# Values product of a causal attention in one piece of 512 columns instead of two halves

## The chip, the cores and the metric

The kernel runs on one core of a Trainium2 chip. The time is the device time of one execution of the whole program, in microseconds (us). Three executions of the kernel before were timed, and one further execution was recorded by the hardware profiler; all rows below are of that one.

The engines are named as the profile names them: PE (TensorE, matrix products; PEld is its loading of weights), DVE (VectorE), ACT (ScalarE), POOL (GpSimd), SP (SyncE, which issues the transfers here). Each engine takes its instructions strictly in the order in which the program gives them, and waits on semaphores that other engines raise.

## The reference

Two layers, each a causal attention of 16 heads of 16 dimensions over 2048 tokens of 256 features, between feed-forward stages. Only the attention matters here. Cut to that, in the first layer:

```python
attn = jnp.einsum('bhqd,bhkd->bhqk', q, k) / math.sqrt(HEAD_DIM)
attn = attn + alibi_bias(seq_len, N_HEADS)[None] + causal_mask(seq_len)[None, None]
attn = jax.nn.softmax(attn, axis=-1)
y = jnp.einsum('bhqk,bhkd->bhqd', attn, v)
```

The second layer has rotary positions in the place of the bias, and the same softmax and product with the values. All of it is in float32.

## The kernel before

The program is a sequence of phases: feed-forward, attention (layer 0), feed-forward, weights, feed-forward, attention (layer 1), feed-forward. `attention_phase` is called once for each layer, and the change lies in it alone.

**Blocks and units.** An attention phase goes through 16 *blocks* (`STEPS`): 4 blocks of 512 queries (`qb` = 0 to 3), and for each of them 4 groups of 4 heads (`hg`). Block (qb, hg) has 4·(qb+1) *units*, one for each tile of 128 keys that its queries may see. So there are 4·(4+8+12+16) = 160 units in a layer. The first four units of a block (u = 0 to 3) lie on the diagonal: of their 512 query columns only 512, 384, 256 and 128 are computed. All later units have 512 columns.

**What a unit does.**
- Scores (S, line 1004): for each of its 4 heads the product of keys and queries into one bank of PSUM, where PE's results stand. Heads go in pairs: the two heads of a pair lie on the two halves of the array's rows, so both run at once. This text calls the four scores of a unit S0 to S3; S0 and S1 are the first pair, S2 and S3 the second. On the diagonal two short products with a constant (line 1002) put the mask in first.
- Exponentials (line 1153): ACT turns each score into a probability in SBUF (`probs`, 3 buffers, each of one unit).
- Values (V, line 1025): PE multiplies the probabilities of all 4 heads with the values, the 4 heads side by side on four column groups of the array, and adds into one bank (`OB`) over all the units of a block.

**The three score banks.** Scores go round a ring of `SB` = 3 banks. Score number i uses bank i mod 3 and so waits until the exponential of score i − 3 has been made (line 1000). In a unit, S3 thus waits for the exponential of S0 of the same unit.

**Maxima.** Before a block is started, the exact row maxima of its scores are needed. PE computes the same products once more with queries and keys exchanged (M, line 984, two heads at a time, mask products in line 981), into a ring of two slots of two banks each, and DVE takes the maxima (line 1077). When the maxima of a block are complete, DVE finishes them, PE transposes them (R, line 1035, `maxima_rows`), ACT copies them (line 1142), and a transfer puts them into rows of the queries. R takes a slot of the same ring as M.

**The order on PE.** It is written out by *places*: unit un has the places 2·un and 2·un + 1. At a place PE issues one pair of scores, then the M products that fall due (`due`: the next block's maxima, spread evenly over the places), now and then R or the transposes of a finished block (O, line 1044, `output`), and last one half of the V of an earlier unit: the half number (p − LAG) with LAG = 3, so unit un − 1's first half stands at the end of unit un's second place and its second half at the end of the following place. `pv_halves` cuts the V columns into two halves where there are more than 256 of them; 256 or fewer are done at once at the first of the two places, and the second place has no V. ACT and DVE follow the same places. `copy_out` (line 1160) copies the finished bank `OB` once the last V of a block is done (`pv`), and the first V of the next block waits for it (`ose`).

A *slot* in this text is the time from one unit's S0 to the next unit's S0.

Of the kernel before, what the change touches and what calls it, by code (L numbers as in the profile page):

```python
# [28 lines left out]
P = 128  # L29
# [3 lines left out]
BLK = 512  # L33
NB = TOK // BLK
TPB = BLK // P
# [9 lines left out]
VW = 32  # L45
# [16 lines left out]
def named(g, nc, prefix, names):  # L62

    sems = [nc.alloc_semaphore(name=f"{prefix}_{n}") for n in names.split()]
    g.sems += sems
    return namedtuple("Semaphores", names)(*sems)
# [781 lines left out]
def attention_phase(nc, g, name, a, qx):  # L848
# [7 lines left out]
    with ExitStack() as ctx:  # L856
        s = named(g, nc, name, names)

        def sb(n, shape, dt):
            return ctx.enter_context(nc.sbuf_tensor(f"{name}_{n}", shape, dt))  # L860

        mrow = XROW + g.bias_rows
        PB = 3
        qt = sb("qt", [P, NPAIR, BLK], F32R)
        vg = sb("vg", [P, NT, HG * VW], F32)
        pr = sb("probs", [P, PB, HG, BLK], F32)
# [7 lines left out]
        vl = [s.vl0, s.vl1, s.vl2, s.vl3]  # L874
        SB, OB = 3, 7
# [10 lines left out]
        LAG, LEAD = 3, 4  # L886
# [3 lines left out]
        def where(unit):  # L890

            st = max(i for i in range(NS) if first[i] <= unit)
            return st, unit - first[st]
# [12 lines left out]
        def due(p):  # L906

            for st in range(NS):
                end = maxima_place(st)
                if p < end:  # L910
                    begin = maxima_place(st - 1)
                    return mbase[st] + -(-(mbase[st + 1] - mbase[st]) * (p - begin) // (end - begin))
            return mbase[NS]

        def max_item(k):

            st = max(i for i in range(NS) if mbase[i] <= k)
            qb = STEPS[st][0]
            p, rest = divmod(k - mbase[st], TPB * (qb + 1))
            t, c = divmod(rest, qb + 1)  # L920
            return st, qb, p, t, c, BLK if c < qb else (t + 1) * P

        def rows_of(h):

            return slice(h % 2 * HALF, h % 2 * HALF + g.krows)

        def key_tile(st, u):
            qb = STEPS[st][0]
            return (TPB * qb + u, u * P) if u < TPB else (u - TPB, 0)

        def v_slot(st, kt):

            qb, hg = STEPS[st]
            return hg if qb == 0 else kt // TPB

        def v_loads(st, j):

            qb, hg = STEPS[st]
            return 1 if qb == 0 else 2 + NG * (qb - max(1, j)) + hg

        def pv_halves(off):
            w = BLK - off
            return [(off, off + w // 2), (off + w // 2, BLK)] if w > 2 * P else [(off, BLK), None]

        def slot_bank(r):
            return SB + 2 * (r % 2)

# [2 lines left out]
        @block.tensor  # L950
        def _(e):
            free = [None, None]
            ring = 0
            read = 0

            def open_slot():

                if free[ring % 2] is not None:
                    e.wait_ge(*free[ring % 2])
                return slot_bank(ring)  # L960

            def close_slot(sem, value):
                nonlocal ring
                free[ring % 2] = (sem, value)
                ring += 1

            def max_products(k):
                nonlocal read
                st, qb, p, t, c, w = max_item(k)
                hg = STEPS[st][1]  # L970
                if k == mbase[st]:
                    if qb == 0:
                        e.wait_ge(s.qrest if hg else s.ql, QLOAD)
                    else:
                        e.wait_ge(s.ql, QLOAD * (NG * (qb - 1) + hg + 2))
                bank = open_slot()
                pair = hg * HG // 2 + p
                for x in range(2):
                    half = slice(x * HALF, (x + 1) * HALF)
                    for m in range(2 if c == qb else 0):  # L980
                        e.matmul(g.ps[:, bank + x, w - P:w], g.tri[half, (2 + m) * P:(3 + m) * P],  # L981
                                 g.tri[half, m * P:(m + 1) * P], start=m == 0, stop=False, skip_group_check=True)
                for x in range(2):
                    e.matmul(g.ps[:, bank + x, 0:w], qt[rows_of(x), pair, t * P:(t + 1) * P],  # L984
                             g.kt[rows_of(x), pair, c * BLK:c * BLK + w], start=c < qb, stop=True,
                             skip_group_check=c == qb).then_inc(s.amm, 1)
                read += 1
                close_slot(s.mx, read)

            def scores(un, half):  # L990
                st, u = where(un)
                kt, off = key_tile(st, u)
                hp = STEPS[st][1] * HG // 2 + half
                if u == 0 and half == 0:
                    e.wait_ge(s.cdma, 32 * (st + 1))
                for x in range(2):
                    i = 4 * un + 2 * half + x
                    rows = slice(x * HALF, (x + 1) * HALF)
                    if i >= SB:
                        e.wait_ge(s.ex, i - SB + 1)  # L1000
                    for c in range(2 if u < TPB else 0):
                        e.matmul(g.ps[:, i % SB, off:off + P], g.tri[rows, c * P:(c + 1) * P],  # L1002
                                 g.tri[rows, (2 + c) * P:(3 + c) * P], start=c == 0, stop=False, skip_group_check=True)
                    e.matmul(g.ps[:, i % SB, off:BLK], g.kt[rows_of(x), hp, kt * P:(kt + 1) * P],  # L1004
                             qt[rows_of(x), hp, off:BLK], start=u >= TPB, stop=True,
                             skip_group_check=u < TPB).then_inc(s.st, 1)

            def values(un, half):
                st, u = where(un)
                kt, off = key_tile(st, u)  # L1010
                tiles = first[st + 1] - first[st]
                cols = pv_halves(off)[half]
                if half == 0:
                    j = v_slot(st, kt)
                    e.wait_ge(s.ex, 4 * un + 4)
                    if u % TPB == 0:
                        e.wait_ge(vl[j], 16 * v_loads(st, j))
                    if u == 0 and st:
                        e.wait_ge(s.ose, st)
                if cols is None:  # L1020
                    return
                lo, hi = cols
                kv = v_slot(st, kt) * TPB + kt % TPB
                for h in range(HG):
                    ins = e.matmul(g.ps[h * VW:(h + 1) * VW, OB, lo:hi], vg[:, kv, h * VW:(h + 1) * VW],  # L1025
                                   pr[:, un % PB, h, lo:hi], start=u == 0 and half == 0, stop=u == tiles - 1,
                                   skip_group_check=True)
                if hi == BLK:
                    ins.then_inc(s.pv, 1)

            def maxima_rows(st):
                e.wait_ge(s.cfin, st + 1)
                psb = g.ps[:, open_slot(), :].bitcast(BF16)
                for t in range(TPB):
                    ins = e.transpose(psb[0:MROWS * HG, t * P:(t + 1) * P], crow[:, t, :], g.identb[:, :])  # L1035
                ins.then_inc(s.ct, 1)
                close_slot(s.ctc, st + 1)

            def output(st):
                nonlocal read  # L1040
                e.wait_ge(s.ose, st + 1)
                bank = open_slot()
                for t in range(TPB):
                    ins = e.transpose(g.ps[:, bank, t * P:(t + 1) * P], osb[:, t * P:(t + 1) * P], g.ident[:, :])  # L1044
                ins.then_inc(s.ot, 1)
                read += 1
                close_slot(s.mx, read)

            for k in range(due(0)):
                max_products(k)  # L1050
            maxima_rows(0)
            for p in range(PLACES):
                if p < 2 * UNITS:
                    scores(p // 2, p % 2)
                for k in range(due(p), due(p + 1)):
                    max_products(k)
                for st in range(1, NS):
                    if p == row_place(st):
                        maxima_rows(st)
                for st in range(NS - 1):  # L1060
                    if p == out_place(st):
                        output(st)
                if p >= LAG:
                    values((p - LAG) // 2, (p - LAG) % 2)
            output(NS - 1)

        @block.vector
# [389 lines left out]
```

## Time and profile before

| | us |
|---|---|
| three runs | 1997.28, 2001.26, 2012.34 |
| their median | 2001.26 |
| the profiled execution's own time | 1982.62 |
| its span, first to last instruction | 1980.8 |
| busy in it: PE / DVE / ACT | 1613.5 / 1307.1 / 947.0 |

The span is divided by the phases in time: layer 0's attention lies at about 325 to 772 us, layer 1's at about 1278 to 1762 us. PE is busy for most of both, but the ends of matrix products in the trace are modelled, so the distances between the *starts* of PE's groups are what tells its pace. The granted TensorE clock is 1.00 where it is 2.4 GHz and 0.50 where it is 1.2 GHz; in a stretch that has both, the mean stands there. A PE product of float32 operands, as V is, leaves two records for each instruction, so one V of four heads shows as x8.

### The profile page before, as it was taken

Reading aid. Unit: us, or ns where it says so; the run is one execution under the profiler, and the core shown is the slowest. Engines: PE = TensorE matmul, PEld = TensorE weight load, DVE = VectorE, ACT = ScalarE, POOL = GpSimd, SP = SyncE. Lnnn points to the kernel's source line nnn. Section 1 sums busy time; section 2 is a strip of 40 time slices with the busy share of each in tenths; the row PEclk is TensorE's granted clock in tenths of the full one; section 3 lists DMA queues with packets and bytes.
Section 4 is the critical chain, followed back from the end, with each engine's and each line's share of the span. In section 5 each row is a group of like instructions: output and inputs, shape, how many; then the busy total and the mean of one; then the engine's idle time right before and its main releaser. Section 6 shows DMA issues by size and latency. Waiting matters only on the chain. (4 is left out here: it accounts for less than half of the span.)

```text
span 1980.8 us, 33210 instructions
## 1 busy us (share of the span) xinstructions
PE 1613.5 (81%) x13356; PEld 1009.9 (51%) x13356; DVE 1307.1 (66%) x1987; ACT 947.0 (48%) x1883; POOL 261.8 (13%) x195
## 2 busy tenths in 40 slices
PE   1687626899999999786898585499999999998896
PEld 0476514444444445676677564254444444456785
DVE  7665405878889861565699552366678888614897
ACT  3343212466767786444343111135557667862342
POOL 5333000000000000232143221000000000000243
PEclk9998866899999999898899787567689989998998
DMA  5000992111111010100000179401011110100000
GB/s 183 22 1 9 193 210 72 43 48 43 39 48 38 23 29 7 43 0 22 32 1 0 27 183 199 81 27 41 26 46 40 38 37 23 30 5 1 1 21 22
DMA packets 79716, 96.78 MB, mean 49 GB/s; under 512 B 6565, under 2 KB 54309, under 8 KB 77734
## 3 DMA queue, kind: packets, MB, share of 16 engines
q1 hardware_dynamic: 79574, 94.80, 18.9%
q8 instruction: 100, 1.64, 0.4%
q14 instruction: 42, 0.34, 0.1%
HBM read 66.72 MB, written 30.54 MB: 49 GB/s over the span
## 5 line engine op out<-in xcount | busy, mean ns | idle before, releaser
L1077 DVE TENSOR_REDUCE l_att_maxima<-psum 128x2 f32<-128x1024 f32 (+3 forms) x640 | 666.2, 1064 | 241.0 <-PE psum L984 233.5
L1153 ACT ACTIVATE l_att_probs<-psum 128x512 f32<-128x512 f32 (+3 forms) x1280 | 605.8, 531 | 281.9 <-PE psum L1004 259.8
L1025 PE MATMUL psum<-l_att_probs,l_att_vg 128*32 128x256 f32 (+2 forms) x4608 | 378.3, 402 | 1.3 <-ACT l_att_o L1160 0.7
L1004 PE MATMUL psum<-l_att_qt,l_kt 51*128 51x512 f32 (+6 forms) x1280 | 337.2, 479 | 7.5 <-ACT l_att_probs L1153 7.5
L984 PE MATMUL psum<-l_kt,l_att_qt 59*128 59x512 f32 (+7 forms) x1280 | 298.3, 445 | 10.7 <-DVE l_att_maxima L1077 9.2
L1004 PEld LDWEIGHTS psum<-l_att_qt,l_kt 59*128 59x128 f32 (+1 forms) x1280 | 146.5, 198 | 171.2 <-ACT l_att_probs L1153 148.8
L136 POOL TENSOR_TENSOR rstd<-var,mhalf 128x4 f32<-128x4 f32 x24 | 24.3, 1012 | 1320.1 <-DVE var L115 1320.1
L1025 PEld LDWEIGHTS psum<-l_att_probs,l_att_vg 128*32 128x32 f32 x4608 | 94.9, 111 | 153.8 <-issue 102.0
L981 PE MATMUL psum<-tri 64*128 64x128 bf16 x1024 | 93.5, 250 | 93.9 <-DMA l_att_qt<-qx_alibi 43.2
L984 PEld LDWEIGHTS psum<-l_kt,l_att_qt 59*128 59x128 f32 (+1 forms) x1280 | 147.1, 213 | 27.9 <-DVE l_att_maxima L1077 26.6
L981 PEld LDWEIGHTS psum<-tri 64*128 64x128 bf16 x1024 | 37.2, 106 | 135.8 <-DMA l_att_qt<-qx_alibi 43.9
L1002 PE MATMUL psum<-tri 64*128 64x128 bf16 x1024 | 84.0, 233 | 7.4 <-DMA l_att_qt<-l_att_ct 7.2
L1002 PEld LDWEIGHTS psum<-tri 64*128 64x128 bf16 x1024 | 33.8, 96 | 109.7 <-ACT l_att_probs L1153 65.6
L1142 ACT ACTIVATE l_att_ct<-psum 12x512 fp32r<-12x512 bf16 x32 | 18.7, 585 | 122.7 <-PE psum L1035 122.3
L696 PE MATMUL psum<-l_qkv_xh,l_wqkv_h 128*128 128x512 f32 x96 | 45.8, 477 | 30.1 <-DVE l_qkv_xl L156 22.1
L1109 DVE RECIPROCAL l_att_rinv<-psum 128x16 f32<-128x16 f32 x32 | 8.0, 250 | 90.5 <-PE psum L1044 90.5
L579 POOL TENSOR_TENSOR ffn1a_hl<-ffn1a_abs,ffn1a_hh 128x512 fp32r<-128x512 f32 x32 | 51.7, 1645 | 84.5 <-ACT ffn1a_hh L437 84.5
L579 POOL TENSOR_TENSOR ffn1b_hl<-ffn1b_abs,ffn1b_hh 128x512 fp32r<-128x512 f32 x32 | 51.7, 1644 | 84.6 <-ACT ffn1b_hh L437 84.6
L360 PE MATMUL psum<-ffn0b_xh,w_ternary 128*128 128x512 f32 x128 | 53.2, 416 | 9.2 <-DVE ffn0b_h L484 7.8
L360 PE MATMUL psum<-ffn0a_xh,w_ternary 128*128 128x512 f32 x128 | 53.2, 416 | 9.2 <-DVE ffn0a_h L484 7.8
L360 PE MATMUL psum<-ffn1b_xh,wgu_h 128*128 128x512 f32 x128 | 51.3, 401 | 3.9 <-DVE ffn1b_xl L156 2.8
L360 PE MATMUL psum<-ffn1a_xh,wgu_h 128*128 128x512 f32 x128 | 51.3, 401 | 3.9 <-DVE ffn1a_xl L156 2.8
(196 smaller groups left out, 2893.3 us busy)
## 6 DMA issues: line engine op xcount, KB each, us to landing
l_att_vg<-v_scratch SPq DMA_DIRECT2D x80, 256.0 KB, 2.9
qk_scratch<-l_qkv_parts SPq DMA_DIRECT2D x32, 512.0 KB, 12.2
l_kt<-qk_scratch SPq DMA_DIRECT2D x48, 256.0 KB, 9.0
l_att_qt<-qk_scratch SPq DMA_DIRECT2D x156, 64.0 KB
v_scratch<-l_qkv_vst SPq DMA_DIRECT2D x8, 1024.0 KB, 14.3
l_att_qt<-qk_scratch SPq DMA_DIRECT2D x12, 192.0 KB
set_raw<-in_w_gu SPq DMA_DIRECT2D x2, 1024.0 KB, 7.6
x_resident<-in_x SPq DMA_DIRECT2D x1, 2048.0 KB, 15.4
```

Of the source, the lines that this page charges most:

```text
L136: e.tensor_tensor(g.rstd[:, :], g.var[:, :], g.mhalf[:, :], ALU.pow).then_inc(s.rstd, 1)
L360: ins = e.matmul(g.ps[:, slots[c] + half, :], w_up[w][:, k, col:col + P], xp[x][:, k, :], start=k == 0 and q == 0, stop=k == KD - 1 and q ...
L579: e.tensor_tensor(hl[:, c // GCH, c % GCH, :], hs[:, c // GCH, c % GCH, :], hh[:, c // GCH, c % GCH, :].bitcast(F32), ALU.subtract).then_i ...
L696: ins = e.matmul(g.ps[:, bank, :], wq[w][:, k, col:col + P], xp[x][:, k, :], start=k == 0 and q == 0, stop=k == KD - 1 and q == len(terms) ...
L981: e.matmul(g.ps[:, bank + x, w - P:w], g.tri[half, (2 + m) * P:(3 + m) * P], g.tri[half, m * P:(m + 1) * P], start=m == 0, stop=False, ski ...
L984: e.matmul(g.ps[:, bank + x, 0:w], qt[rows_of(x), pair, t * P:(t + 1) * P], g.kt[rows_of(x), pair, c * BLK:c * BLK + w], start=c < qb, sto ...
L1002: e.matmul(g.ps[:, i % SB, off:off + P], g.tri[rows, c * P:(c + 1) * P], g.tri[rows, (2 + c) * P:(3 + c) * P], start=c == 0, stop=False, s ...
L1004: e.matmul(g.ps[:, i % SB, off:BLK], g.kt[rows_of(x), hp, kt * P:(kt + 1) * P], qt[rows_of(x), hp, off:BLK], start=u >= TPB, stop=True, sk ...
L1025: ins = e.matmul(g.ps[h * VW:(h + 1) * VW, OB, lo:hi], vg[:, kv, h * VW:(h + 1) * VW], pr[:, un % PB, h, lo:hi], start=u == 0 and half == ...
L1077: e.tensor_reduce(mp[:, 2 * p:2 * p + 2, t, c], g.ps[:, bank:bank + 2, 0:w], AX.X, ALU.max).then_inc(s.mx, 1)
L1142: e.activation(ctt[:, :], psb[0:MROWS * HG, 0:BLK], ACT.Copy).then_inc(s.ctc, 1)
L1153: e.activation(pr[:, un % PB, h, off:BLK], g.ps[:, i % SB, off:BLK], ACT.Exp, scale=HD ** -0.5).then_inc(s.ex, 1)
```

## The change

V of a unit is issued in one piece of all its columns (512, 384, 256 or 128), at the place where the first half stood; the second half's place has no V. `pv_halves` goes away. The waits in front of V stay the same ones. `SB`, `LAG`, the units, the maxima and the programs of ACT, DVE and SP are as before.

```diff
-            def values(un, half):
+            def values(un):
                 st, u = where(un)
                 kt, off = key_tile(st, u)
                 tiles = first[st + 1] - first[st]
-                cols = pv_halves(off)[half]
-                if half == 0:
-                    j = v_slot(st, kt)
-                    e.wait_ge(s.ex, 4 * un + 4)
...
-                if cols is None:
-                    return
-                lo, hi = cols
-                kv = v_slot(st, kt) * TPB + kt % TPB
+                j = v_slot(st, kt)
+                e.wait_ge(s.ex, 4 * un + 4)
...
+                kv = j * TPB + kt % TPB
                 for h in range(HG):
-                    ins = e.matmul(g.ps[h * VW:(h + 1) * VW, OB, lo:hi], vg[:, kv, h * VW:(h + 1) * VW],
-                                   pr[:, un % PB, h, lo:hi], start=u == 0 and half == 0, stop=u == tiles - 1,
-                                   skip_group_check=True)
-                if hi == BLK:
-                    ins.then_inc(s.pv, 1)
+                    ins = e.matmul(g.ps[h * VW:(h + 1) * VW, OB, off:BLK], vg[:, kv, h * VW:(h + 1) * VW],
+                                   pr[:, un % PB, h, off:BLK], start=u == 0, stop=u == tiles - 1, skip_group_check=True)
+                ins.then_inc(s.pv, 1)
...
-                if p >= LAG:
-                    values((p - LAG) // 2, (p - LAG) % 2)
+                if p >= LAG and (p - LAG) % 2 == 0:
+                    values((p - LAG) // 2)
```

Two places show what moves. The first is PE in the middle of a block, in layer 0, where units have full width. S is `psum<-l_att_qt,l_kt`, M is `psum<-l_kt,l_att_qt` with its masks from `tri`, V has the widths 32x256 and 32x512. Before:

```order
L1004 MATMUL psum<-l_att_qt,l_kt 128x512 x2
L984 MATMUL psum<-l_kt,l_att_qt 128x512 x2
L1025 MATMUL psum<-l_att_probs,l_att_vg 32x256 x4
L1004 MATMUL psum<-l_att_qt,l_kt 128x512 x2
L981 MATMUL psum<-tri 128x128 x4
L984 MATMUL psum<-l_kt,l_att_qt 128x512 x2
L1025 MATMUL psum<-l_att_probs,l_att_vg 32x256 x4
```

With the change (its lines are numbered a little lower: 1000 is S, 977 and 980 are M, 1016 is V):

```order
L1000 MATMUL psum<-l_att_qt,l_kt 128x512 x2
L980 MATMUL psum<-l_kt,l_att_qt 128x512 x2
L1000 MATMUL psum<-l_att_qt,l_kt 128x512 x2
L977 MATMUL psum<-tri 128x128 x4
L980 MATMUL psum<-l_kt,l_att_qt 128x512 x2
L1016 MATMUL psum<-l_att_probs,l_att_vg 32x512 x4
```

The V group between the two pairs of scores is gone; between the first pair and the second only M is left, and all of V stands behind the second M.

The second place is PE at the start of a block in layer 0, from the second place of unit 1 to the transposes of the block before (O). Before:

```order
L981 MATMUL psum<-tri 128x128 x4
L984 MATMUL psum<-l_kt,l_att_qt 128x512 x2
L1025 MATMUL psum<-l_att_probs,l_att_vg 32x256 x4
L1002 MATMUL psum<-tri 128x128 x2
L1004 MATMUL psum<-l_att_qt,l_kt 128x256
L1002 MATMUL psum<-tri 128x128 x2
L1004 MATMUL psum<-l_att_qt,l_kt 128x256
L984 MATMUL psum<-l_kt,l_att_qt 128x512 x4
L1044 MATMUL psum<-consts,l_att_o 128x128 x4
L1025 MATMUL psum<-l_att_probs,l_att_vg 32x256 x4
```

With the change:

```order
L977 MATMUL psum<-tri 128x128 x4
L980 MATMUL psum<-l_kt,l_att_qt 128x512 x2
L1016 MATMUL psum<-l_att_probs,l_att_vg 32x512 x4
L998 MATMUL psum<-tri 128x128 x2
L1000 MATMUL psum<-l_att_qt,l_kt 128x256
L998 MATMUL psum<-tri 128x128 x2
L1000 MATMUL psum<-l_att_qt,l_kt 128x256
L980 MATMUL psum<-l_kt,l_att_qt 128x512 x4
L1033 MATMUL psum<-consts,l_att_o 128x128 x4
```

The first V of the block, which waits for the copy of the bank `OB`, is now whole and stands ahead of unit 2; behind O there is none any more.

## Rows read from the trace of the kernel before

**Rows 1.** The page's first line.

```profile
span 1980.8 us, 33210 instructions
```

**Rows 2.** Stretches (from:to, length; busy per engine, granted clock, DMA): attention, layers 0, 1.

```profile
325.00:772.00 447.00, 420.18 (x4598) 192.24 (x4598) 341.54 (x404) 315.90 (x667) 0.00 (x0) 0.96 0.13 36
1278.00:1762.00 484.00, 461.06 (x4598) 208.30 (x4596) 342.44 (x404) 316.20 (x667) 0.00 (x0) 0.86 0.11 32
```

**Rows 3.** PE in order of time (start, length, line), full slot, layer 1.

```profile
1662.34 0.49 PE L1004 MATMUL psum<-l_att_qt,l_kt 51*128 51x512 f32 x2
...
1663.00 0.64 PE L1025 MATMUL psum<-l_att_probs,l_att_vg 128*32 128x256 f32 x8
1663.57 0.50 PE L1004 MATMUL psum<-l_att_qt,l_kt 51*128 51x512 f32 x2
...
1664.81 0.50 PE L1004 MATMUL psum<-l_att_qt,l_kt 51*128 51x512 f32 x2
```

**Rows 4.** PE in order of time, units 4 and 5 of a block, layer 1.

```profile
1508.92 0.42 PE L1025 MATMUL psum<-l_att_probs,l_att_vg 128*32 128x128 f32 x8
1509.28 0.50 PE L1004 MATMUL psum<-l_att_qt,l_kt 51*128 51x512 f32 x2
...
1509.85 0.39 PE L1004 MATMUL psum<-l_att_qt,l_kt 51*128 51x512 f32 x1
1510.46 0.49 PE L1004 MATMUL psum<-l_att_qt,l_kt 51*128 51x512 f32 x1 [0.21 <-ACT l_att_probs L1153]
...
1511.11 0.64 PE L1025 MATMUL psum<-l_att_probs,l_att_vg 128*32 128x256 f32 x8
1511.68 0.50 PE L1004 MATMUL psum<-l_att_qt,l_kt 51*128 51x512 f32 x2
```

**Rows 5.** ACT in the same stretch.

```profile
1509.81 2.07 ACT L1153 ACTIVATE l_att_probs<-psum 128x512 f32<-128x512 f32 x4 [0.19 <-PE psum L1004]
```

**Rows 6.** PE's waits in layer 0 (waiter, releaser: total us, times, longest).

```profile
PE psum L1035 <- DVE l_att_maxima L1077: 6.9, 9, 0.9
PE psum L981 <- DVE l_att_maxima L1077: 6.2, 11, 1.4
PE psum L1004 <- ACT l_att_probs L1153: 3.8, 16, 0.5
```

**Rows 7.** PE in order of time, V of 192 columns.

```profile
1505.36 0.53 PE L1025 MATMUL psum<-l_att_probs,l_att_vg 128*32 128x192 f32 x8
1505.83 0.28 PE L1002 MATMUL psum<-tri 64*128 64x128 bf16 x3
```

**Rows 8.** PE in order of time in the last block, which has no M.

```profile
1743.72 0.50 PE L1004 MATMUL psum<-l_att_qt,l_kt 51*128 51x512 f32 x2
1744.15 0.64 PE L1025 MATMUL psum<-l_att_probs,l_att_vg 128*32 128x256 f32 x8
...
1745.91 0.49 PE L1004 MATMUL psum<-l_att_qt,l_kt 51*128 51x512 f32 x2
```

**Rows 9.** PE in order of time, unit 0 of the first block of qb = 1.

```profile
382.26 0.48 PE L1004 MATMUL psum<-l_att_qt,l_kt 59*128 59x512 f32 x2
...
383.52 0.47 PE L1004 MATMUL psum<-l_att_qt,l_kt 59*128 59x512 f32 x1
```

**Rows 10.** PE and ACT, unit 1 of a block: S0, and the copy of `OB`.

```profile
407.92 0.43 PE L1004 MATMUL psum<-l_att_qt,l_kt 59*128 59x384 f32 x2
...
409.22 0.60 ACT L1160 ACTIVATE l_att_o<-psum 128x512 f32<-128x512 f32 x1
```

**Rows 11.** Stretch as in rows 2: block (2, 3), layer 0.

```profile
579.44:615.39 35.95, 33.08 (x358) 14.53 (x359) 33.09 (x37) 24.25 (x51) 0.00 (x0) 1.00 0.13 38
```

**Rows 12.** PE in order of time at half the clock, layer 0.

```profile
398.67 0.79 PE L1004 MATMUL psum<-l_att_qt,l_kt 59*128 59x512 f32 x2
...
399.82 1.08 PE L1025 MATMUL psum<-l_att_probs,l_att_vg 128*32 128x256 f32 x8
400.83 0.79 PE L1004 MATMUL psum<-l_att_qt,l_kt 59*128 59x512 f32 x2
```

More of the change, by code:

```diff
@@ L939, in v_loads @@
             return 1 if qb == 0 else 2 + NG * (qb - max(1, j)) + hg
-        def pv_halves(off):
-            w = BLK - off
-            return [(off, off + w // 2), (off + w // 2, BLK)] if w > 2 * P else [(off, BLK), None]
         def slot_bank(r):
@@ L1011, in values @@
                 tiles = first[st + 1] - first[st]
-                cols = pv_halves(off)[half]
-                if half == 0:
-                    j = v_slot(st, kt)
-                    e.wait_ge(s.ex, 4 * un + 4)
[L1016 to L1019, printed above, removed]
-                if cols is None:
-                    return
-                lo, hi = cols
-                kv = v_slot(st, kt) * TPB + kt % TPB
-                for h in range(HG):
-                    ins = e.matmul(g.ps[h * VW:(h + 1) * VW, OB, lo:hi], vg[:, kv, h * VW:(h + 1) * VW],
-                                   pr[:, un % PB, h, lo:hi], start=u == 0 and half == 0, stop=u == tiles - 1,
-                                   skip_group_check=True)
-                if hi == BLK:
-                    ins.then_inc(s.pv, 1)
+                j = v_slot(st, kt)
+                e.wait_ge(s.ex, 4 * un + 4)
+                if u % TPB == 0:
+                    e.wait_ge(vl[j], 16 * v_loads(st, j))
+                if u == 0 and st:
+                    e.wait_ge(s.ose, st)
+                kv = j * TPB + kt % TPB
+                for h in range(HG):
+                    ins = e.matmul(g.ps[h * VW:(h + 1) * VW, OB, off:BLK], vg[:, kv, h * VW:(h + 1) * VW],
+                                   pr[:, un % PB, h, off:BLK], start=u == 0, stop=u == tiles - 1, skip_group_check=True)
+                ins.then_inc(s.pv, 1)
             def maxima_rows(st):
```

## The prediction

> **What bounds the kernel now.** I read the stretches first: the two attention phases last 447 and 484 us [rows 2] of the span of 1980.8 us [rows 1], and the change touches nothing else. PE is busy for 94% and 95% of them, DVE and ACT for some 70%, so PE's pace is the first suspect. Its timeline shows what one unit costs: from S0 to the next unit's S0 there are 1664.81 − 1662.34 = 2.47 us [rows 3], two equal places of 1.23 to 1.24 us, each with a pair of scores, an M and half a V. Nothing in that stretch waits: PE goes from group to group, and V takes 1663.57 − 1663.00 = 0.57 us of each place [rows 3].
>
> That is not the whole story. In the middle of the same block stands one place where a V is missing, because the tile before it had at most 256 columns and was done at once. There [rows 4] the unit's S2 follows the M at once (1509.85), but S3 starts only at 1510.46, released by an exponential. The list of waits has this 16 times in layer 0 [rows 6], once for each of its 16 blocks. What the reader is to see: S3 needs the bank of S0, so it comes no sooner than S0's product, its exponential and the semaphores between them allow: 1510.46 − 1509.28 = **1.18 us** after S0 [rows 4]. Its parts are S0 until the exponential starts (1509.81 − 1509.28 = 0.53 us), the exponential and the way back; four exponentials in a row take 2.07 us [rows 5], so ACT is not busy all the time, it is late by latency. In a full unit S3 is issued 1.23 us after S0 [rows 3]: the half V between the pairs covers this chain with 0.05 us to spare. The change takes that cover away in every unit.
>
> **The change, part by part.** A unit with the change is S0 S1, M, S2 S3, M, whole V, as the order shows.
>
> *The whole V.* V of 128, 192 and 256 columns takes 0.36 (1509.28 − 1508.92) [rows 4], 0.47 [rows 7] and 0.57 us [rows 3] up to the next score. That is 0.107 us for each 64 columns, and 0.14 us that a group costs whatever its width. So 512 columns take 0.57 + 4·0.107 = 1.00 us in place of 1.14: 0.14 us saved, in 128 units of a layer (the 160 without two diagonal tiles of each block). 512 columns are not in the trace; the bounds are 0.9 (if the slope falls) and 1.14 us (nothing saved). I take 1.00, as three points lie on one line.
>
> Of this cost the Trainium skill (TensorE: Matmul & The Clock Gate, Back-to-back issue gap) has another account: a warm product costs its columns and 2.5 ns. By that, merging two groups of eight records saves 0.02 us and a whole V takes 1.12 us. The three widths speak for 0.14 us per group.
>
> *A full unit with M (u ≥ 5).* S3 at 1.18 us; from S3 to V 1511.11 − 1510.46 = 0.65 us [rows 4]; V 1.00 us. Sum **2.83 us against 2.47**, +0.36: the 0.14 us saved are paid, and a hole of about 0.5 us comes. The same number comes from unit 5 itself, which has the pattern of the change with a V of 256: 1511.68 − 1509.28 = 2.40 us [rows 4], and 0.43 more for the missing 256 columns. There are 56 such units in a layer: 3 in each of two blocks of qb = 1; 7, 7, 3 and 4 in qb = 2; 11, 11 and 7 in qb = 3. 56·0.36 = 20.2 us. Two things come off. M's mask products, in about a third of the places, lie in the hole where they fall in the first place: 20·0.07, some 1.5 us. And R, which waits for a slot because DVE is behind (6.9 us in 9 waits [rows 6]), finds DVE less pressed when units are longer; I take half of it, 3.5 us, between none and all. Left: **15 us**.
>
> *Full units without M* (4 in block (3, 2), 11 in (3, 3), when no maxima are left to make). Now 1745.91 − 1743.72 = 2.19 us. New: S3 at 1.18, to V 0.43 (1744.15 − 1743.72) [rows 8], V 1.00: 2.61, +0.42. 15·0.42 = **6.3 us**.
>
> *The first five units of a block.* Unit 0 has masks, before as after: S3 comes at 383.52 − 382.26 = 1.26 us [rows 9] in place of 1.18, and the unit loses what a full one loses, about 0.35. In unit 1 the whole V waits for the copy of `OB`, which ACT starts 409.22 − 407.92 = 1.30 us after S0 and ends 0.60 later, at 1.90 [rows 10]; with V of 1.00 that is over 2.9 us, again 0.4 more than two places of 1.24. Units 2 and 3 get rid of half a V of 256 and one of 192 columns (0.57 and 0.47). In unit 2 the next M needs a slot that DVE holds by then, which takes it back; in unit 3 I leave 0.35 of it. Unit 4 has V of 128 columns, as now. Net +0.4 us, between 0 and +0.8, for 12 blocks: **5 us**.
>
> *Crowded units.* When qb is about to grow, the next block has more maxima than the places of this one, and DVE is what ends last: 33.09 us of 35.95 in block (2, 3) [rows 11]. There the hole costs nothing as long as DVE is behind. 20 units, and the 16 of qb = 0, which wait for maxima and their transfer: +0.05 on the first, **1 us**, between 0 and 5.
>
> *Order and other engines.* No DMA and nothing of ACT, DVE, POOL or SP changes. The whole V raises `pv` a place earlier than its second half did, so what waits for it (probability buffers, the copy of `OB`, the loads of values) is not later in PE's order. The new place of V queues the next unit's S0 behind S3's wait: that is the cost above.
>
> *Half clock.* The granted clock is 0.96 in layer 0, but 0.86 in layer 1 [rows 2]. At 1.2 GHz a place takes 400.83 − 398.67 = 2.16 us [rows 12], a unit 4.32. There S0 takes 0.79 instead of 0.50 us, so S3 comes at about 1.48; to V about 1.15 (399.82 − 398.67); V of 512 is 1.01 + 0.85 = 1.86: 4.49, +0.17 only, as slower products cover more of the exponential. A mean of 0.86 over 484 us is 0.28·484 = 135 us at half clock, some 30 units of 4.32 us; I take half of them for full units past the diagonal: −15·0.19 = −3 us.
>
> **Sum.** 15 + 6.3 + 5 + 1 = 27 us for a layer, twice, less 3: **+51 us**, from 1982.6 to about 2033 us for the profiled execution. The three runs' median, 2001.26, is 18.6 us above that execution, which the trace does not explain; I carry it over as it is: **2050 us**, 2.4% slower. (About 1%, 20 us, is what a measurement of this kernel tells from no change.)
>
> **The rivals.**
> 1. *PE is all that binds, and the hole closes.* Then only the saving is left: 2·128·0.14 = 36 us, 1965 us, faster. It decides at one point: S0's exponential has to be over when PE reaches S3, 0.6 us after S0 in the new order, where its score alone takes 0.5. For it: PE's 94%, and ACT's spare time. Against it: the sixteen waits. 5%.
> 2. *Other waits give the time back.* PE waits for DVE for 6.9 + 6.2 us in two of its lines in layer 0 [rows 6]. If all of that, and the like of it in layer 1, went, and the diagonal units cost nothing, 2·(6.9 − 3.5 + 6.2 + 5) = 29 us come off: 2021 us, just within 1%. 10%.
> 3. *The clock falls.* PE with holes does less in a given time, and layer 1 ran at 0.86 already [rows 2]. If a third of its full units with M or without (some 20) went to half clock, at 4.49 instead of 2.83 us, 33 us come on top: 2083 us. Against it: in rows 4 the clock held where the hole stands now. 12%.
> 4. *Merging saves nothing.* A whole V of 2·0.57 = 1.14 us adds 0.14 us in the 56 + 15 + 24 units of a layer where V ends the chain: 2·95·0.14 = 27 us, 2077 us. The three widths speak against it. 5%. The 2.5 ns of the Trainium skill would give nearly this, 2073 us.
>
> My forecast has 68%. That the change does not do what it says is no rival: the order shows V whole.
>
> **Range and chances.** The forecast's own bounds (R 0 to 6.9, first units 0 to 0.8, crowded 0 to 5 in each layer, runs that start from 1997 to 2012) give 2022 to 2075; rival 4 and half of rival 3 lie in the upper part, rival 2 at the lower end. I give 2018 to 2088. Slower by over 1%: forecast, rivals 3 and 4, 85%; within 1%: rival 2, 10%; faster: rival 1, 5%.
>
> **What the profile would show.** Right: V of 512 columns in about 1.00 us; S3 0.6 us behind S2 in nearly every full unit, with PE's waits for the exponentials counted in the hundreds instead of 16 a layer; a slot of 2.83 us, 2.6 without M; R's waits shorter. Wrong: S3 right behind S2 and slots of 2.33 us; or V far from 1.00 us; or the granted clock of layer 1 well under 0.86, by which the time would be past 2080 us.

## The result, and the profile after

| | kernel before | with the change |
|---|---|---|
| median of four runs each, us | 1999.27 | 2053.49 |
| lowest to highest, us | 1980.77 to 2012.34 | 2040.95 to 2063.55 |
| profiled execution's own time, us | 1982.62 | 2053.92 |
| its span, us | 1980.8 | 2052.1 |

The ratio is 1.03, 95% interval 1.0201 to 1.0399: slower. A second measurement of the same two kernels gave 2052.59 against 1987.99 us, ratio 1.0357 [1.0247, 1.0468]. A ratio leaves out executions that are over 1.5% slower than the fastest of their kernel, so it is not quite the quotient of the medians.

From the page of the changed kernel, two groups of instructions (busy time, mean ns of one, and the idle time before them with what ended it).

```profile
L1000 PE MATMUL psum<-l_att_qt,l_kt 51*128 51x512 f32 (+6 forms) x1280 | 407.1, 472 | 34.9 <-ACT l_att_probs L1142 34.3
...
L1016 PE MATMUL psum<-l_att_probs,l_att_vg 128*32 128x512 f32 (+3 forms) x2560 | 330.4, 591 | 2.5 <-ACT l_att_o L1149 1.1
```

V is busy for 330.4 us in place of 378.3, but the scores now stand behind 34.9 us of idle time, 7.5 before, nearly all of it ended by exponentials.

Where those waits are: PE in order of time, one full unit of layer 0 with the change (start, length, line; in brackets the idle time ahead of it and its releaser). It answers to [rows 3, 4].

```profile
647.76 0.50 PE L1000 MATMUL psum<-l_att_qt,l_kt 59*128 59x512 f32 x2
648.09 0.40 PE L980 MATMUL psum<-l_kt,l_att_qt 59*128 59x512 f32 x2
648.32 0.39 PE L1000 MATMUL psum<-l_att_qt,l_kt 59*128 59x512 f32 x1
648.94 0.49 PE L1000 MATMUL psum<-l_att_qt,l_kt 59*128 59x512 f32 x1 [0.22 <-ACT l_att_probs L1142]
648.94 0.73 PE L980 MATMUL psum<-l_kt,l_att_qt 59*128 59x512 f32 x2
649.59 1.07 PE L1016 MATMUL psum<-l_att_probs,l_att_vg 128*32 128x512 f32 x8
650.59 0.50 PE L1000 MATMUL psum<-l_att_qt,l_kt 59*128 59x512 f32 x2
```

The slot is 650.59 − 647.76 = 2.83 us. S3 starts 648.94 − 647.76 = 1.18 us after S0, V 0.65 us later, and V takes 1.00 us up to the next score. The hole between S2 and S3 is 0.62 us from start to start, of which the trace calls only 0.22 us a wait, because M's modelled end reaches into it. ACT in the same stretch, which answers to [rows 5]:

```profile
648.29 2.06 ACT L1142 ACTIVATE l_att_probs<-psum 128x512 f32<-128x512 f32 x4 [0.78 <-PE psum L1000]
```

ACT works 2.06 us and then waits 0.78 us for PE: each of the two waits for the other once in a unit. PE's waits in layer 0 (total us, times, longest), for [rows 6]:

```profile
PE psum L1000 <- ACT l_att_probs L1142: 16.7, 65, 0.5
PE psum L977 <- DVE l_att_maxima L1066: 11.0, 22, 1.5
...
PE psum L1024 <- DVE l_att_maxima L1066: 4.5, 9, 1.0
```

S waits for exponentials 65 times in place of 16 (69 in layer 1), and R for DVE 4.5 us in place of 6.9.

Stretches of the changed kernel (from:to, length; busy per engine; granted clock; DMA): the attention phases, as [rows 2], and the last block, (3, 3), of each layer.

```profile
323.94:806.04 482.10, 434.86 (x3592) 192.56 (x3588) 339.90 (x404) 307.87 (x668) 0.00 (x0) 0.96 0.12 34
1316.76:1830.69 513.93, 471.21 (x3591) 205.30 (x3587) 340.33 (x404) 308.48 (x668) 0.00 (x0) 0.87 0.11 30
...
767.30:806.53 39.23, 33.17 (x224) 11.66 (x227) 0.68 (x2) 30.18 (x64) 0.00 (x0) 1.00 0.03 8
...
1778.08:1831.49 53.41, 49.28 (x224) 15.11 (x226) 0.68 (x2) 30.58 (x64) 0.00 (x0) 0.63 0.02 6
```

The same block in layer 0 of the kernel before:

```profile
738.35:772.82 34.47, 33.65 (x336) 14.26 (x339) 0.68 (x2) 31.01 (x66) 0.00 (x0) 1.00 0.03 9
```

With the change it takes 39.23 us in layer 0 and 53.41 in layer 1; before, it took 34.47 in both. The clock column tells the two apart: 1.00, and 0.63 as the mean of a block that falls to 1.2 GHz. PE in that block of layer 1, as it falls, for [rows 8, 10, 12]:

```profile
1782.80 1.07 PE L1016 MATMUL psum<-l_att_probs,l_att_vg 128*32 128x512 f32 x8 [0.45 <-ACT l_att_o L1149]
...
1787.63 0.73 PE L1000 MATMUL psum<-l_att_qt,l_kt 51*128 51x512 f32 x3
1788.81 0.50 PE L1000 MATMUL psum<-l_att_qt,l_kt 51*128 51x512 f32 x1 [0.45 <-ACT l_att_probs L1142]
...
1794.82 1.93 PE L1016 MATMUL psum<-l_att_probs,l_att_vg 128*32 128x512 f32 x8
1796.68 1.22 PE L1000 MATMUL psum<-l_att_qt,l_kt 51*128 51x512 f32 x3
1798.16 0.79 PE L1000 MATMUL psum<-l_att_qt,l_kt 51*128 51x512 f32 x1 [0.26 <-ACT l_att_probs L1142]
1798.88 1.93 PE L1016 MATMUL psum<-l_att_probs,l_att_vg 128*32 128x512 f32 x8
```

The first V of the block waits for the copy of `OB`, as foreseen. At full clock S3 stands 1.18 us after S0 (1787.63, 1788.81). At half clock it is 1.48 us (1796.68, 1798.16), and the slot, V to V, is 1798.88 − 1794.82 = 4.06 us in place of the 2.60 of the same units in layer 0.

**Where the 71.3 us between the two spans are.** By blocks, from the first score to the end of the last one, in us:

| stretch | layer 0 | layer 1 |
|---|---|---|
| qb = 0 and 1 | +10.2 | −4.4 |
| qb = 2 | +7.0 | +2.5 |
| (3, 0) to (3, 2) | +12.9 | +13.0 |
| (3, 3) | +4.8 | +18.9 |
| attention phase | +34.9 | +30.0 |

Of the rest, 6.4 us, 5.0 lie between the two phases (505.2 us before, 510.2 after), in code that the change doesn't touch. The rows from qb = 2 to (3, 3) of layer 0, and (3, 0) to (3, 2) of layer 1 ran at full clock in both kernels; there the change costs what it costs by its order. The other cells also hold the half clock, which comes and goes: in the blocks of qb = 0 and 1 it took some 32 us before and 41 after in layer 0, 109 and 86 in layer 1; in qb = 2 of layer 1, 25 and 10.

### The profile page after: what moved, and what is told of

Read it like the earlier page. It is cut to its first block and busy times, and to the rows that moved or that the text cites. A ratio compares the mean times of both kernels' runs of the same rounds, so it can differ in the third digit from the quotient of the medians.

```text
span 2052.1 us, 29114 instructions
## 1 busy us (share of the span) xinstructions
PE 1647.5 (80%) x11308; PEld 1014.2 (49%) x11308; DVE 1303.2 (64%) x1987; ACT 930.5 (45%) x1883; POOL 261.7 (13%) x195
## 5 line engine op out<-in xcount | busy, mean ns | idle before, releaser
L1142 ACT ACTIVATE l_att_probs<-psum 128x512 f32<-128x512 f32 (+3 forms) x1280 | 594.4, 536 | 370.7 <-PE psum L1000 365.8
L1000 PE MATMUL psum<-l_att_qt,l_kt 51*128 51x512 f32 (+6 forms) x1280 | 407.1, 472 | 34.9 <-ACT l_att_probs L1142 34.3
L980 PE MATMUL psum<-l_kt,l_att_qt 59*128 59x512 f32 (+7 forms) x1280 | 344.7, 443 | 17.0 <-DVE l_att_maxima L1066 16.3
L1016 PE MATMUL psum<-l_att_probs,l_att_vg 128*32 128x512 f32 (+3 forms) x2560 | 330.4, 591 | 2.5 <-ACT l_att_o L1149 1.1
L1000 PEld LDWEIGHTS psum<-l_att_qt,l_kt 59*128 59x128 f32 (+1 forms) x1280 | 179.2, 201 | 274.2 <-ACT l_att_probs L1142 216.9
L977 PE MATMUL psum<-tri 64*128 64x128 bf16 x1024 | 116.1, 246 | 106.6 <-DMA l_att_qt<-qx_alibi 44.5
L980 PEld LDWEIGHTS psum<-l_kt,l_att_qt 59*128 59x128 f32 (+1 forms) x1280 | 170.6, 210 | 31.5 <-DVE l_att_maxima L1066 29.4
L977 PEld LDWEIGHTS psum<-tri 64*128 64x128 bf16 x1024 | 46.1, 103 | 146.4 <-DMA l_att_qt<-qx_alibi 45.2
L998 PEld LDWEIGHTS psum<-tri 64*128 64x128 bf16 x1024 | 41.0, 97 | 138.8 <-ACT l_att_probs L1142 68.0
L998 PE MATMUL psum<-tri 64*128 64x128 bf16 x1024 | 101.2, 231 | 9.0 <-DMA l_att_qt<-l_att_ct 7.2
L1016 PEld LDWEIGHTS psum<-l_att_probs,l_att_vg 128*32 128x32 f32 x2560 | 52.9, 111 | 83.9 <-ACT l_att_probs L1142 54.7
L1131 ACT ACTIVATE l_att_ct<-psum 12x512 fp32r<-12x512 bf16 x32 | 18.6, 581 | 118.9 <-PE psum L1024 118.8
```

The lines of the kernel that those rows point to most:

```text
L1016: ins = e.matmul(g.ps[h * VW:(h + 1) * VW, OB, off:BLK], vg[:, kv, h * VW:(h + 1) * VW], pr[:, un % PB, h, off:BLK], start=u == 0, stop=u ...
L1142: e.activation(pr[:, un % PB, h, off:BLK], g.ps[:, i % SB, off:BLK], ACT.Exp, scale=HD ** -0.5).then_inc(s.ex, 1)
```

## The experiments

The theory: the whole V takes the cover from the way S0, exponential, bank free (1.18 us), and three banks leave PE waiting there. Rivals: V itself is dearer or cheaper in one piece; PE or DVE would bind anyway; the clock makes the difference. Each kernel was timed in rounds with the kernel before on the same chip; the ratio is to that one.

**Moving without merging** (edit of the kernel before):

```diff
-                if p >= LAG:
-                    values((p - LAG) // 2, (p - LAG) % 2)
+                if p >= LAG and (p - LAG) % 2 == 0:
+                    values((p - LAG) // 2, 0)
+                    values((p - LAG) // 2, 1)
```

> V stays in two halves of 256 columns, but both stand behind the second M: the move without the merge. Theory (the ring of three banks: S3 waits for S0's exponential and nothing covers it): the hole is there as with the change, S3 1.18 us after S0, and two V groups in a row take 1.00 us plus 0 to 0.14, so a full unit takes 2.83 to 2.97 us and the kernel about 2050 to 2085 us. Rival (the whole piece of 512 columns is what costs): with halves the unit is back at about 2.47 us and the kernel at 2000 us.

Measured: 2047.86 us against 1990.46, ratio 1.0272 [1.0213, 1.0331]. PE in one full unit of it:

```profile
724.23 0.50 PE L1004 MATMUL psum<-l_att_qt,l_kt 59*128 59x512 f32 x2
...
725.41 0.50 PE L1004 MATMUL psum<-l_att_qt,l_kt 59*128 59x512 f32 x1 [0.22 <-ACT l_att_probs L1154]
...
726.07 1.07 PE L1025 MATMUL psum<-l_att_probs,l_att_vg 128*32 128x256 f32 x16
727.07 0.50 PE L1004 MATMUL psum<-l_att_qt,l_kt 59*128 59x512 f32 x2
```

The slot is 2.84 us and S3 comes at 1.18: the move alone makes the whole loss. Two halves back to back (x16) take 727.07 − 726.07 = 1.00 us, as the single piece does. So the 0.14 us that the prediction read as the price of a group are paid when PE goes over from scores and maxima to V and back, once for each stretch of V, however many groups lie in it. The Trainium skill (TensorE: Matmul & The Clock Gate, Back-to-back issue gap) has 2.5 ns beside the columns for a warm product; groups that stand together bear out that it is little: merging two saves some 0.005 us here (0.996 against 1.001 us, the medians of 45 full units of the change and 44 of this run at full clock), against the 0.02 us that the prediction estimated from that figure. On the going over the same skill (TensorEngine Tiling (Array Packing), Key Properties) says that a change of the tiling mode drains TensorE. S and M lie on two row halves and V on four column groups, so the 0.14 us may be that drain; no run here shows it apart.

**V between the two pairs, in one piece** (edit of the changed kernel):

```diff
-                if p >= LAG and (p - LAG) % 2 == 0:
+                if p > LAG and (p - LAG) % 2:
                     values((p - LAG) // 2)
```

> V whole, but behind the first pair of scores and its M, between the pairs, where the second half stood. Theory: the same ring bites one pair later. S2 S3, M, S0 S1 now follow each other without a V, so S1 waits for the exponential of S2 of the unit before, 1.18 us after S2; a full unit again takes 2.83 us, the kernel about 2050 us, and PE's waits for exponentials have the same number with S1 as the waiter. Rival (V stood too late in its unit, and the late place is what costs): the unit falls to 2.33 us (2.47 less one group's 0.14), the kernel to about 1965 us.

Measured: 2075.55 against 1990.46, ratio 1.0374 [1.0294, 1.0454]. PE in order of time:

```profile
660.55 0.51 PE L1000 MATMUL psum<-l_att_qt,l_kt 59*128 59x512 f32 x2
...
661.13 0.39 PE L1000 MATMUL psum<-l_att_qt,l_kt 59*128 59x512 f32 x1
661.74 0.49 PE L1000 MATMUL psum<-l_att_qt,l_kt 59*128 59x512 f32 x1 [0.22 <-ACT l_att_probs L1142]
```

After V come S2 and S3 (660.55); of the next unit S0 goes at once and S1 waits, 661.74 − 660.55 = 1.19 us after S2, whose bank it needs. The hole is the same, one pair further on, as expected. The time was missed by 25 us: the last block stood at half clock in both layers (54.36 and 54.30 us), the blocks of qb = 2 were at it for 66 us in place of 10, and units with R took 4.14 us in place of 3.47.

**All maxima into the hole** (one line more in the changed kernel's `due`, so that both places' M stand between the pairs):

```diff
         def due(p):
+            p += p % 2
```

> As the change, but both M of a unit stand between the pairs of scores, none behind the second pair. Theory: the second M moves out of the chain into the hole; S3 still 1.18 us after S0, then V 0.43 us later as in units without M, V 1.00: 2.61 us for a full unit in place of 2.83; 56 units a layer give about 24 us, kernel about 2030 us, more or less 10 for crowded units, where three M in one place wait for DVE. Rival (PE's work is the bound): moving M changes nothing, 2.83 us and 2053 us.

Measured: 2069.3 against 1990.46, ratio 1.0367 [1.0301, 1.0433]. PE in a full unit, then its waits in layer 0:

```profile
642.83 0.50 PE L1001 MATMUL psum<-l_att_qt,l_kt 59*128 59x512 f32 x2
...
645.44 0.50 PE L1001 MATMUL psum<-l_att_qt,l_kt 59*128 59x512 f32 x2
```

```profile
PE psum L981 <- DVE l_att_maxima L1067: 16.7, 21, 1.9
PE psum L978 <- DVE l_att_maxima L1067: 14.8, 20, 1.8
PE psum L1034 <- DVE l_att_maxima L1067: 13.5, 13, 1.2
PE psum L1025 <- DVE l_att_maxima L1067: 8.6, 11, 1.1
```

The full slot is 2.61 us, as expected, and still the kernel is no faster than the change, where 2030 us were expected. Two M in a row find the two slots of their ring in use: these four waits for DVE come to 53.6 us, against 27.0 of the same four lines in the change (M 8.3, its masks 11.0, O 3.2, R 4.5). Layer 0 shows both sides: block (3, 0) takes 44.56 us in place of 45.82, the crowded (2, 3) 42.70 in place of 37.60, in part at half clock. A full hole pays only where what fills it finds its buffers free.

**V inside the first pair** (edit of the changed kernel; the call at the end of the place goes, but for the last two units):

```diff
                 for x in range(2):
+                    if x and not half and un >= 2:
+                        values(un - 2)
```

> V whole, put between the two scores of a first pair: S0, V, S1, M, S2 S3, M. Theory: every score is now over 1.18 us behind the one whose bank it takes, so the hole is gone and PE's waits for exponentials nearly vanish; what is lost is that S0 and S1 no longer run at once. PE's own work by the starts in the trace: S0 to V 0.43, V 1.00, S1 with its M 0.34, 0.24 to S2, 0.34 to M, 0.24 to the next S0, or about 2.6 us a full unit; kernel 2010 to 2030 us. Rival (a whole V is too long an item wherever it stands): 2.83 us or more, 2053 us or more.

Measured: 2052.86 against 1990.46, ratio 1.0271 [1.0198, 1.0345]. A stretch at full clock, then two units of (3, 2) that have no M:

```profile
662.20 0.50 PE L1002 MATMUL psum<-l_att_qt,l_kt 59*128 59x512 f32 x1
...
663.38 0.50 PE L1002 MATMUL psum<-l_att_qt,l_kt 59*128 59x512 f32 x1
663.81 1.06 PE L1018 MATMUL psum<-l_att_probs,l_att_vg 128*32 128x512 f32 x8
...
763.55 0.73 PE L1002 MATMUL psum<-l_att_qt,l_kt 59*128 59x512 f32 x3
764.73 0.50 PE L1002 MATMUL psum<-l_att_qt,l_kt 59*128 59x512 f32 x1 [0.45 <-ACT l_att_probs L1144]
765.16 1.06 PE L1018 MATMUL psum<-l_att_probs,l_att_vg 128*32 128x512 f32 x8
```

I had expected that here no score waits for a bank. That was wrong. S1 stands behind V (662.20), the next unit's S0 takes the same bank three scores later, and comes 663.38 − 662.20 = 1.18 us after it; then 0.43 us to V, and 1.00 us of V: 2.61. In a unit with M, PE's own work comes to the same 2.6 us, so the slot alone can't tell the two apart. The units without M can: there only S2 and S3 stand between, and S0 still comes 764.73 − 763.55 = 1.18 us after S1, held by an exponential. The time was missed, too, with both last blocks at half clock (54.49 and 54.47 us). This is the general form. Wherever one undivided V stands among the four scores of a unit, the first score behind it and the last before the next V share a bank of three. So a slot is at least 1.18 + 0.43 + 1.00 = **2.61 us**, more than the 2.47 of two halves. In the change M stands behind S3, outside the chain, and adds 0.22: 2.83.

**A fourth bank, and the control for it.** The three score banks, the two slots of two and `OB` fill PSUM's eight banks, so the ring of maxima gives one up: three slots of one bank, and DVE takes the maxima of each head alone. The control has the same maxima and three banks for scores.

```diff
-        SB, OB = 3, 7
+        SB, OB = 4, 7
...
-            return SB + 2 * (r % 2)
+            return SB + r % 3
...
-                e.tensor_reduce(mp[:, 2 * p:2 * p + 2, t, c], g.ps[:, bank:bank + 2, 0:w], AX.X, ALU.max).then_inc(s.mx, 1)
...
+                for x in range(2):
+                    e.wait_ge(s.amm, 2 * k + 1 + x)
+                    e.tensor_reduce(mp[:, 2 * p + x, t, c:c + 1], g.ps[:, slot_bank(ring), 0:w], AX.X, ALU.max).then_inc(s.mx, 1)
...
```

> The change with a ring of four score banks in place of three. The bank comes from the maxima: their ring of two slots of two banks becomes three slots of one bank, and DVE takes the maxima of one head at a time. Theory: S3 now waits for the score before S0, long done, so the hole is gone. PE by the starts in the trace: 0.34 + 0.24 + 0.34 + 0.33 + 1.00 = 2.25 us a full unit, if DVE keeps up: it has four reductions of 512 columns, for which a pair of 256 columns, 0.69 us long, is the nearest row, so 2.4 to 2.8 us and DVE may become the bound. In the units without M there is no DVE: 0.34 + 0.43 + 1.00 = 1.8, or ACT's four exponentials at 0.49, 2.0 us, in place of 2.60. Kernel 1960 to 2020 us. Rival (a whole V is too long an item): 2.60 without M stays, kernel 2050 us or more.

> The same single-bank maxima, with the score ring left at three banks (one bank is unused): the control that differs from the four-bank kernel in that one number. Theory: hole as with the change, S3 1.18 us after S0, 2.83 us a full unit unless DVE asks for more, 2.60 without M, kernel 2050 us or a little more. Rival (it is the maxima's ring that matters): as the four-bank kernel.

Measured: with four banks 2134.77 against 1987.99, ratio 1.0776 [1.0659, 1.0894]; the control 2179.28, ratio 1.1012 [1.0892, 1.1131]. Four banks, PE and then DVE around the same unit:

```profile
665.04 0.49 PE L984 MATMUL psum<-l_kt,l_att_qt 59*128 59x512 f32 x2 [0.84 <-DVE l_att_maxima L1068]
...
666.46 0.50 PE L1002 MATMUL psum<-l_att_qt,l_kt 59*128 59x512 f32 x2
666.80 0.39 PE L984 MATMUL psum<-l_kt,l_att_qt 59*128 59x512 f32 x2
667.03 0.40 PE L1002 MATMUL psum<-l_att_qt,l_kt 59*128 59x512 f32 x2
...
669.47 0.50 PE L1002 MATMUL psum<-l_att_qt,l_kt 59*128 59x512 f32 x2
```

```profile
664.21 2.63 DVE L1068 TENSOR_REDUCE l_att_maxima<-psum 128x1 f32<-128x512 f32 x4 [0.19 <-PE psum L984]
667.23 2.57 DVE L1068 TENSOR_REDUCE l_att_maxima<-psum 128x1 f32<-128x512 f32 x4 [0.40 <-PE psum L984]
```

S2 and S3 now start together, 0.57 us after S0 (x2 at 667.03): the hole is gone. But the slot is 3.01 us, because DVE needs 2.57 to 2.63 us for four maxima and waits 0.40 for the next products: from one pair of M to the next (665.04, 666.80) the whole V and two scores take 1.76 us, more than the 1.3 of the two maxima that DVE has meanwhile. So the absolute time was missed by over 100 us in both, and only the pair says something. With the same DVE the control has S3 at 1.18 us, and its full units with M take the same 3.0 us: there DVE and not the ring sets the slot. Where no M is left its units take 2.60 us at full clock against 1.96 and 2.11 here.

The kernel before with the same four banks and single maxima:

> The kernel before (V in halves) with the four score banks and single-bank maxima. Theory: with halves the chain of 1.18 us was covered already, so a fourth bank gives nothing in a full unit: 2.47 us if DVE keeps up. Units without M, 2.19 us before, are bound by the ring in part and fall to about 2.0 (two S to V of 0.43 and two V of 0.57). Kernel 1980 to 2010 us. If the whole V with four banks is below this, merging pays once the ring is out of the way.

Measured: 2083.65, ratio 1.0476 [1.0312, 1.064]. Full units 2.60 us (DVE again), units without M 1.99 in place of 2.18. The fourth bank helps the halves, too, where DVE is out of it. The forecast of 1980 to 2010 us fell for the same reason as above. And its last sentence is answered: no. With the hole gone in both, the whole V is slower (2134.77 against 2083.65 us, full units 3.01 against 2.60), as half a V keeps PE from M for a shorter time: in blocks (3, 0) and (3, 1) of layer 0, DVE waits 7.0 us for M there, against 17.3 with the whole V. So besides the ring of scores, the ring of maxima can make a whole V too long an item.

**The change a second time**, for the clock of its last block:

> The change itself once more, for the clock. In its first profile the last block of layer 1 stood at half clock with slots of 4.07 us and cost some 14 us more than the same block of layer 0 (2.60 us). If that is a state that this order of work gets into, it is there again, in one layer or the other, though it need not be in the same one. If it was chance, both layers show 2.60. Time 2040 to 2065 us either way.

Measured: the ratio above, slots of 2.83 and 2.60 us at full clock as in the first profile, and (3, 3) at half clock in both layers, 54.17 and 53.91 us: three of four last blocks in two profiles, so not the chance of one execution.

**A fourth bank at the end alone.** In the last block and the four units before it no M is left. Once R, too, is through, two units ahead of the block, one bank of the ring of maxima joins the ring of scores; DVE's work is unchanged. The edit is the same in the change and in the kernel before:

```diff
+        TAIL = 4 * (first[NS - 1] - 2)
+        banks = [i % SB if i < TAIL else (0, 1, 2, SB + 1)[i % 4] for i in range(4 * UNITS)]
...
-                    if i >= SB:
-                        e.wait_ge(s.ex, i - SB + 1)
+                    if last_user(i) is not None:
+                        e.wait_ge(s.ex, last_user(i) + 1)
+                    elif i >= TAIL:
+                        e.wait_ge(s.mx, read)
```

`last_user(i)` is the last score before i in the same bank. The change with it:

> The change, V whole, with the fourth score bank only from unit 14 of block (3, 2) on, as in the tail of the kernel before. Nothing of the maxima changes, so this is the ring alone. Theory: up to there 2.83 us a full unit as with the change; from there the hole is gone, S3 follows S2 at once, and a unit takes ACT's 2.0 us in place of 2.60: 11 units of block (3, 3) and two before, some 0.6 us each, a little in its first five, 8 to 10 us a layer at full clock. With that density the last block should also keep full clock, where the change lost 15 us in one layer or both. Kernel 2005 to 2035 us. Rival (a whole V is too long an item): 2.60 us and half clock stay, 2050 us.

Measured: 2013.06 against 1990.92, ratio 1.0123 [1.0072, 1.0174], within what was expected. The last block in both layers, then ACT in it:

```profile
765.42:797.26 31.84, 30.89 (x224) 11.46 (x227) 0.68 (x2) 29.38 (x64) 0.00 (x0) 1.00 0.03 9
1761.03:1792.85 31.82, 30.87 (x224) 11.45 (x226) 0.68 (x2) 29.36 (x64) 0.00 (x0) 1.00 0.03 10
```

```profile
781.75 14.47 ACT L1150 ACTIVATE l_att_probs<-psum 128x512 f32<-128x512 f32 x28
```

31.8 us where the change had 39.2 or 53 to 54, in full clock throughout, and ACT runs 28 exponentials without a gap, 0.52 us each: now it is the bound. Nothing but the bank that a score waits for was changed, and with V whole all the same, the loss of this block is gone. In all other blocks the slots stay at 2.83 us at full clock.

The kernel before with it, in five rounds:

> The kernel before, V in halves, with a fourth score bank only from unit 14 of block (3, 2) on, where no maxima are left and one of their banks stands idle. Theory: the units there, 2.19 us before and held in part by the ring of three, fall to the 2.0 us of ACT's four exponentials, as they did with four banks throughout, while all units before keep their 2.47 us. 18 units of a layer, 0.2 us each, less in the first five of the last block: 3 to 4 us a layer, 6 to 8 in all, 0.3 to 0.4%: the slots can show it, the times hardly. Rival (the ring does not bind in units with halves): slots of 2.19 us stay. Clock: the last block did without half clock in the first profile of the kernel before; a shorter slot is denser and should keep it.

Measured: 1979.4 against 1990.28 us, ratio 0.9955 [0.9912, 0.9999]: faster, but only just clear of no change. Its last block:

```profile
741.42:773.25 31.83, 31.23 (x336) 11.89 (x339) 0.68 (x2) 29.44 (x65) 0.00 (x0) 1.00 0.03 9
1711.81:1743.66 31.85, 31.24 (x336) 11.88 (x338) 0.68 (x2) 29.45 (x65) 0.00 (x0) 1.00 0.04 10
```

That is 2.6 us less than 34.47 in each layer, with slots of 1.99 us. Block (3, 2) gives back 0.3 of it (39.69 against 39.38 us), so the slots show 4.6 us, 0.2% of the time: within the interval, and less than the 6 to 8 expected. With four banks, halves and whole V take the same time there.

## Why the prediction was right, and where its sum was not

The forecast was the one that came: slower, by the hole in front of S3. 2050 us were forecast, 2053.49 and 2052.59 measured, both in the range.

| step | forecast | measured, full clock |
|---|---|---|
| V of 512 columns | 1.00 us | 1.00 |
| S3 after S0; S3 to V | 1.18; 0.65 | 1.18; 0.65 |
| full slot with M | 2.83 | 2.83 to 2.84 |
| slot without M | 2.61 | 2.60 to 2.61 |
| first five units of (3, 0) | +0.4 | 12.77 to 13.46, +0.69 |
| R's waits, layer 0 | −3.5 | 6.9 to 4.5, −2.4 |
| crowded units 5, 6, 7 of (2, 3) | +0.05 each | +0.43, +0.24, +0.29 |
| blocks of qb = 2 and 3, layer 0 | +24 (27.3 less the shares of qb = 0 and 1) | +24.7 |

PE in the second place of unit 2 of (3, 0), layer 0, with the change:

```profile
639.42 0.50 PE L980 MATMUL psum<-l_kt,l_att_qt 59*128 59x512 f32 x2 [0.36 <-DVE l_att_maxima L1066]
639.86 0.85 PE L1016 MATMUL psum<-l_att_probs,l_att_vg 128*32 128x384 f32 x8
640.64 0.29 PE L998 MATMUL psum<-tri 64*128 64x128 bf16 x4
```

- **The slots** were read from the odd place in unit 5 [rows 4], and held to 0.01 us. What cover a place without V lacks was to be seen in the kernel before. The sixteen waits are not one a block, as the prediction has it: they lie in units 4 and 5 of ten blocks, which changes no sum.
- **0.14 us a group** had the right size for the wrong reason: it is the price of going over to V, not of a group. Rival 4 (V of 1.14 us) is refuted by V's 1.00 us, but its name, that merging saves nothing, is what the first experiment shows.
- **The first five units** were put too low: +0.69 us instead of +0.4 in a block of qb = 3, near the upper bound of 0.8 (in qb = 2 it was +0.41). Units 0, 1 and 3 came near their forecasts: +0.35, +0.36 and −0.32. Unit 2 was put at nothing and lost 0.32. Its M waits for DVE (639.42), as foreseen, which takes back the half V that is gone. But the V that is left has 384 columns in place of 192, 0.78 us (640.64 − 639.86) in place of 0.47 [rows 7]: the sum left these 0.31 us out.
- **Crowded units**: DVE, which ends last there [rows 11], did not cover the hole. It is made up for by R's unit in the same block, which falls from 4.04 to 3.46 us, so that the block as a whole comes out near its forecast.
- **"Waits in the hundreds"** contradicted the prediction's own count of 56 + 15 full units in a layer, near which the 65 and 69 lie. By the same counts the crowded units are 13 and not 20, and the terms named for the range add up to 2027 to 2086 us rather than 2022 to 2075; the range given holds both.
- **The half clock** is the term that failed. It was set at −3 us, from full units that are at half clock anyway; rival 3 had it spread over a third of them, with slots of 4.49 us. In the trace the cost sits in one place: layer 1's last block from unit 5 to its end, at 4.07 us for each unit without M. That is 53.41 − 39.23 = 14.2 us, against a sum that was 13.9 us short in the attention phases (64.9 measured, 51 forecast). That the two agree so well is in part luck, as the half clock of the first blocks moved as well: qb = 0 and 1 came to +10.2 and −4.4 us, where the sum has about 3 in each layer.
- **The base** hid this. The 18.6 us that were carried over from the first three runs were not there in longer measurements (medians of the kernel before 1987.99 to 1990.92). So the cost is rather 62 to 65 us than 51, and the time of 2050 came out so close by luck: base and cost erred against each other by about ten.
- **Rival 1** (PE alone binds) fell at the point named: S3 is late. **Rival 2** (DVE's waits give it back) had R's part, 2.4 us in layer 0, but M's masks waited 11.0 us in place of 6.2.

## What to carry to other kernels

Before work is gathered into larger pieces, look at what the pieces covered: from a product to its freed bank it took 1.18 us here at full clock, whatever the order, and the pieces between two users of one bank are what hid it. The place in the old trace where a piece happens to be missing showed the price to a hundredth. What the pieces feed on the way counts as well, here DVE. A buffer that another stage no longer needs can do more than a new order: here it gave the last block back its loss, and took 0.2% off the kernel before by its slots.

## What the runs showed of the hardware that was not expected

- In the last block, which has no maxima, PE fell to 1.2 GHz and stayed there up to its end in many of the profiles with one stretch of V per unit and three banks. Of the two layers, that was one in the change's first profile and in the moved halves (53.86 us), one in the control with single maxima (54.61), both in the change's second profile, in V between the pairs and in V inside the pair, none in full with the maxima in the hole (39.23 and 43.67 us). It costs some 15 us each time. With the extra bank at the end it didn't occur in either kernel's profile, nor in the kernel before. But the four banks with halves, which have no such hole, had it once (46.66 against 31.84 us), so a hole in front of S3 is not what it takes. Nor did slots of 1.99 us keep the clock there, as the expectations hoped of denser blocks. What makes it fall was not settled.
- The maxima of one head alone took 0.64 to 0.66 us, of a pair 1.23 us in the kernel before (3.69 for three): DVE's work grew by some 5% only. The larger part of the 0.54 us that its unit lost is the wait of 0.40 us, in which a ring of three single banks holds PE up and PE then holds up DVE. With V in halves the same ring gave slots of 2.60 us, no more than the four maxima take.
